# Attention sums three tiles behind, heads taken out first, early attention weights in PSUM

### What does this kernel compute?

```python
qkv = jnp.einsum('bnm,fm->bnf', x, Wqkv).reshape(b, n, 16, 24)
q, k, v = qkv[..., :8], qkv[..., 8:16], qkv[..., 16:]
scores = jnp.einsum('bnhd,bngd->bnhg', q, k) / 8.0
attn = jax.nn.softmax(scores, axis=-1)
s = jnp.einsum('bnhg,bngd->bnhd', attn, v).reshape(b, n, -1) @ Wproj.T + bproj
...
for e in range(8):
    h = jax.nn.relu(xn @ w1[e] + b1[e])
    h = jax.nn.relu(h @ w2[e] + b2[e])
    out = out + cw[..., e:e + 1] * (h @ w3[e] + b3[e])
x = x + s * silu(out)
```

### What does the change do?

- G1 is 14 in place of 16. The attention weights of the first G1 tiles are written to and read from PSUM banks 4 and 5, not SBUF; their score sums share bank 3.
- Sums over heads run three tiles behind the projection of q, k and v for all tiles (before: three for the first 19, then two), all in bank 7. In the tiles of four in which VectorE takes heads out, it does so ahead of the tile's product, and TensorE sums and projects after the first expert step.
- On VectorE the maxima of the tiles summed on TensorE come first in the next tile; on TensorE their sums and transposes back come later in the tile.
- Expert outputs have six buffers in place of four; GpSimd scatters the outputs of the tile before ahead of its weighing.
- Layer-1 means of a chunk are written to bank 7.
- The tile loop runs one tile longer, and the gates of the end are spread over the last three tiles.

```diff
-G1 = 16
+G1 = 14
...
-        return [n for n in range(NTILE) if n + (3 if n < G1 + 3 else 2) == g]
+        return [n for n in range(NTILE) if n + 3 == g]
...
-        return {NTILE: range(0, 3), NTILE + 1: range(3, 7), NTILE + 2: range(7, NB)}.get(g, ())
+        return {NTILE + 1: range(0, 4), NTILE + 2: range(4, 8), NTILE + 3: range(8, NB)}.get(g, ())
...
-        y2 = [part(P) for _ in range(4)]
+        y2 = [wm[:, k // 2, k % 2, :] for k in range(6)]
...
+        def weights_of(g):
+
+            return banks[4 + g % 2][:, 0:H * H] if g < G1 else A[g % 2]
...
             for g in range(G1, NTILE):
-                weigh_v(g)
-                while sent <= min(steps(g)[-1] - 2 if steps(g) else NT2 - 1, NT2 - 1):
+                while sent <= (steps(g - 1)[-1] - 2 if steps(g - 1) else -1):
                     scatter2(sent)
                     sent += 1
+                weigh_v(g)
+            while sent < NT2:
+                scatter2(sent)
+                sent += 1
...
-                av_(A[g % 2], S[g % 2], ACT.Exp, scale=0.125).then_inc(b_a.sem, 1)
+                av_(weights_of(g), S[g % 2], ACT.Exp, scale=0.125).then_inc(b_a.sem, 1)
...
             def weigh_v(g):
...
-                a_b = A[g % 2].rearrange("p (h g) -> p g h", h=H).unsqueeze(3).to_broadcast([P, H, H, HD])
+                a_b = weights_of(g).rearrange("p (h g) -> p g h", h=H).unsqueeze(3).to_broadcast([P, H, H, HD])
...
-                v.tensor_tensor(oT1, banks[heads_bank(i)][:, :], rdT, ALU.mult).then_inc(b_oT.sem, 1)
+                v.tensor_tensor(oT1, banks[7][:, :], rdT, ALU.mult).then_inc(b_oT.sem, 1)
...
# VectorE
             def tile1(g):
 
+                if G1 < g <= NTILE and on_pe(g - 1):
+                    maxima(g - 1)
+                    less_maxima(g - 1)
+                for i in range(NB):
+                    if g == i * TB + TB + 3:
+                        heads_out(i)
                 if g < NTILE:
                     product(g)
...
-                    if g == i * TB + TB + 2 + late(i):
-                        heads_out(i)
-                if 1 <= g <= NTILE and on_pe(g - 1):
+                if 1 <= g <= G1:
                     maxima(g - 1)
                     less_maxima(g - 1)
...
# TensorE
             def rows_T3(k):
                 pe.wait_ge(d_x[k % NX2], (k // NX2 + 1) * 16)
+                if k in (1, 2):
+                    pe.wait_ge(b_avv.sem, b_avv.at(G1 - 3 + k, 1))
...
             def tile1(g):
                 if g + 1 < NTILE:
                     qkv1(g + 1)
-                for n in summed_in(g):
-                    sum_heads(n)
-                if g < NTILE and on_pe(g):
+                if g <= G1 + TB or g % TB != 3:
+                    for n in summed_in(g):
+                        sum_heads(n)
+                if g < G1:
                     sum_parts(g)
+                    parts_back(g)
                 for k in steps(g)[:1]:
                     expert_step(k)
-                if g < NTILE and on_pe(g):
-                    parts_back(g)
+                if g > G1 + TB and g % TB == 3:
+                    for n in summed_in(g):
+                        sum_heads(n)
+                if G1 <= g < NTILE and on_pe(g):
+                    sum_parts(g)
                 for i in range(NB):
                     if g == i * TB + TB + 1 + late(i):
                         inverses_T(i)
+                    if g == i * TB + TB + 3:
+                        project(i)
                 for k in steps(g)[1:]:
                     expert_step(k)
-                for i in range(NB):
-                    if g == i * TB + TB + 2 + late(i):
-                        project(i)
+                if G1 <= g < NTILE and on_pe(g):
+                    parts_back(g)
```

More of the change, by code:

```diff
@@ L115, in summed_in @@
     def summed_in(g):
-        return [n for n in range(NTILE) if n + (3 if n < G1 + 3 else 2) == g]
+        return [n for n in range(NTILE) if n + 3 == g]
     def gates(g):
-        return {NTILE: range(0, 3), NTILE + 1: range(3, 7), NTILE + 2: range(7, NB)}.get(g, ())
-    def heads_bank(i):
-        return 5 if i == 1 else 7
+        return {NTILE + 1: range(0, 4), NTILE + 2: range(4, 8), NTILE + 3: range(8, NB)}.get(g, ())
     ctx = ExitStack()
@@ L339, in two_layers @@
         d_w = [sem(f"d_w{u}") for u in range(NW2)]
-        d_sc = [sem(f"d_sc{u}") for u in range(4)]
+        d_sc = [sem(f"d_sc{u}") for u in range(6)]
         d_T = signal("d_T")
@@ L446, in load_rows @@
                 if k >= NX2:
-                    sp.wait_ge(d_sc[(k - NX2) % 4], ((k - NX2) // 4 + 1) * 16)
+                    sp.wait_ge(d_sc[(k - NX2) % 6], ((k - NX2) // 6 + 1) * 16)
                 sp.dma_start(x2s[k % NX2], xs2_v[k]).then_inc(d_x[k % NX2], 16)
@@ L468, in _ @@
                     load_rows(k + 4)
-            for u in range(4):
-                sp.wait_ge(d_sc[u], len(range(u, NT2, 4)) * 16)
+            for u in range(6):
+                sp.wait_ge(d_sc[u], len(range(u, NT2, 6)) * 16)
             for c in range(NX):
@@ L556, in scatter2 @@
                 pool.sem_inc(pool_turn, 1)
-                nc.gpsimd.indirect_dma_start(gs2, bass.IndirectOffsetOnAxis(x2s[k % NX2][:, P:P + 1].bitcast(i32), 0), y2[k % 4], None,
-                                             bounds_check=ntok - 1, oob_is_err=False).then_inc(d_sc[k % 4], 16)
+                nc.gpsimd.indirect_dma_start(gs2, bass.IndirectOffsetOnAxis(x2s[k % NX2][:, P:P + 1].bitcast(i32), 0), y2[k % 6], None,
+                                             bounds_check=ntok - 1, oob_is_err=False).then_inc(d_sc[k % 6], 16)
             row_weights()
@@ L734, in copy_parts @@
                 act.wait_ge(b_racc.sem, b_racc.at(sums_on_pe(g), 0))
-                av_(Rs[g % 2], banks[3 + g % 2 if g < G1 else 0][:, 0:2 * P], ACT.Copy).then_inc(b_rcp.sem, 1)
+                av_(Rs[g % 2], banks[3 if g < G1 else 0][:, 0:2 * P], ACT.Copy).then_inc(b_rcp.sem, 1)
             def spread_rd(i):
@@ L762, in tile1 @@
                     expert_step(k)
+                if G1 <= g < NTILE and on_pe(g):
+                    copy_parts(g)
                 for i in range(NB):
@@ L767, in tile1 @@
                         copy_rd(i)
+                    if g == i * TB + TB + 3:
+                        copy_s(i)
                 for k in steps(g)[1:]:
@@ L771, in tile1 @@
                     exps(g)
-                for i in range(NB):
-                    if g == i * TB + TB + 2 + late(i):
-                        copy_s(i)
             def tanh1(i):
@@ L786, in _ @@
             copy_kv(0)
-            for g in range(NTILE + 3):
+            for g in range(NTILE + 4):
                 tile1(g)
@@ L805, in stats, with mean_var @@
                     v.bn_stats(st_all[:, t, :], x_all[:, t, :])
-            def mean_var(t0, t1):
+            def mean_var(t0, t1, means=None):
                 me, qe, mo, qo = (st_all[:, t0:t1, n] for n in (1, 2, 4, 5))
@@ L817, in mean_var @@
                 link(v.tensor_tensor(mean, me, mo, ALU.add))
-                link(v.tensor_scalar(mean, mean, 0.5, None, ALU.mult))
+                link(v.tensor_scalar(mean if means is None else means, mean, 0.5, None, ALU.mult))
             for c in range(NX):
@@ L1016, in stats1 @@
                 link(r)
-                mean_var(c * CH, (c + 1) * CH)
+                mean_var(c * CH, (c + 1) * CH, banks[7][:, c * CH:(c + 1) * CH])
                 dve.sem_inc(var2_ready, 1)
@@ L1023, in norms1 @@
                 link(v.reciprocal(rstd_all[:, t_], rstd_all[:, t_]))
-                v.scalar_tensor_tensor(nmr_all[:, t_], mv_all[:, t_, 0], -1.0, rstd_all[:, t_], ALU.mult, ALU.mult).then_inc(norm_ready, 1)
+                v.scalar_tensor_tensor(nmr_all[:, t_], banks[7][:, t_], -1.0, rstd_all[:, t_], ALU.mult, ALU.mult).then_inc(norm_ready, 1)
             gated_s(0)
@@ L1060, in denominators @@
                 dve.wait_ge(b_a.sem, b_a.at(g, 1))
-                own_at["den"] = own.add(v.tensor_reduce(den[:, g % TB * H:(g % TB + 1) * H], A[g % 2].rearrange("p (h g) -> p h g", h=H), X, ALU.add))
+                own_at["den"] = own.add(v.tensor_reduce(den[:, g % TB * H:(g % TB + 1) * H], weights_of(g).rearrange("p (h g) -> p h g", h=H), X, ALU.add))
             def weigh_v(g):
@@ L1079, in heads_out @@
                 dve.wait_ge(b_os.sem, b_os.at(i * TB, TB))
-                v.tensor_tensor(oT1, banks[heads_bank(i)][:, :], rdT, ALU.mult).then_inc(b_oT.sem, 1)
+                v.tensor_tensor(oT1, banks[7][:, :], rdT, ALU.mult).then_inc(b_oT.sem, 1)
             def weigh_second(k):
                 dve.wait_ge(d_ya.sem, d_ya.at(k, 1))
-                if k >= 4:
-                    dve.wait_ge(d_sc[k % 4], k // 4 * 16)
-                v.scalar_tensor_tensor(y2[k % 4], banks[3 + k % 3][:, 2 * P:3 * P], x2s[k % NX2][:, P + 2:P + 3], ya[k % 2], ALU.mult, ALU.add).then_inc(d_y.sem, 1)
+                if k >= 6:
+                    dve.wait_ge(d_sc[k % 6], k // 6 * 16)
```

(7 more changed lines are left out.)

### What did one profiled run look like?

The page is one execution under the profiler, slowest core; times in us unless marked ns, Lnnn a source line. Parts: engine busy times, 40 slices in busy tenths (PEclk is TensorE's granted clock), DMA queues, the critical chain, the costliest instruction groups (busy, mean ns, idle before and its releaser), DMA issues.

```text
span 1104.9 us, 21652 instructions
## 1 busy us (share of the span) xinstructions
PE 905.9 (82%) x6507; PEld 787.5 (71%) x6508; DVE 792.5 (72%) x1524; ACT 495.5 (45%) x1439; POOL 567.8 (51%) x397
## 2 busy tenths in 40 slices
PE   0759999799999999954854888699998999988951
PEld 0335555499999999953833777588888888888840
DVE  6737777556666666649758999577777887777865
ACT  1326666443434343424611222355655656655622
POOL 0164555112222222233203888477787788887785
PEclk9889999899999999985556999799999999999975
DMA  9999000001111111124002111345545455545246
GB/s 255 233 222 134 26 26 29 15 26 37 36 36 33 36 31 32 36 67 98 1 0 79 38 43 39 77 116 139 135 132 147 130 139 150 142 128 147 77 116 189
DMA packets 117992, 98.67 MB, mean 89 GB/s; under 512 B 12121, under 2 KB 111333, under 8 KB 117920
## 3 DMA queue, kind: packets, MB, share of 16 engines
q1 hardware_dynamic: 108608, 80.84, 30.9%
q0 software_dynamic: 9312, 16.94, 4.9%
HBM read 65.76 MB, written 34.26 MB: 91 GB/s over the span
## 4 chain that ended last, share of the span: by engine, by line
PE 54%; POOL 11%; issue 11%; DVE 9%; DMA 7%; ACT 3%; SPq 3%; POOLq 0%; DVEq 0%; ACTq 0%
PE bank L1337 12%; PE bank L1348 11%; POOL xs L552 7%; PE bank L1458 5%; PE bank L1291 4%; PE bank L1292 4%; DMA gs<-work 3%; PE bank L1271 3%; DMA xs<-work 2%; PE bank L1398 2%; PE bank L1390 2%; DVE bank L1048 2%; POOL gs L557 2%; PE bank L1384 2%; SPq L420 2%
## 5 line engine op out<-in xcount | busy, mean ns | idle before, releaser
L534 POOL TENSOR_TENSOR work<-work 128x2048 f32<-128x2048 f32 x48 | 195.6, 4075 | 62.4 <-ACT work L724 42.5
L517 POOL DMA_INDIRECT gs<-work x72 | 71.1, 987 | 200.6 <-DVE work L971 196.4
L1458 PEld LDWEIGHTS bank<-ident,work 128*128 128x128 f32 x1024 | 117.7, 144 | 54.3 <-issue 37.1
L1458 PE MATMUL bank<-ident,work 128*128 128x128 f32 x1024 | 126.5, 278 | 29.8 <-DVE work L1080 21.4
L1041 DVE TENSOR_TENSOR work<-bank,work 128x2048 f32<-128x2048 f32 x64 | 146.0, 2282 | 0.2 <-ACT work L730 0.2
L1337 PE MATMUL bank<-work 128*128 128x128 f32 x1152 | 142.1, 277 | 0.0
L1348 PE MATMUL bank<-wts,work 128*128 x1152 | 140.2, 275 | 0.0
L1337 PEld LDWEIGHTS bank<-work 128*128 128x128 f32 x1152 | 136.3, 194 | 0.0
L1348 PEld LDWEIGHTS bank<-wts,work 128*128 128x128 f32 x1152 | 134.2, 192 | 0.0
L552 POOL DMA_INDIRECT xs<-wts,pos_i x64 | 82.9, 1295 | 37.7 <-issue 19.2
L557 POOL DMA_INDIRECT gs<-work x91 | 90.8, 998 | 21.0 <-issue 18.8
(11 more groups left out here) (216 smaller groups left out, 1864.4 us busy)
## 6 DMA issues: line engine op xcount, KB each, us to landing
work<-in_wl SPq DMA_DIRECT2D x182, 193.5 KB, 2.6
wts<-gs SPq DMA_DIRECT2D x16, 512.0 KB, 7.0
xs<-work SPq DMA_DIRECT2D x13, 458.5 KB, 13.7
work<-xs SPq DMA_DIRECT2D x91, 65.5 KB, 2.5
xs<-work SPq DMA_DIRECT2D x8, 580.5 KB, 12.7
work<-xs SPq DMA_DIRECT2D x72, 64.5 KB, 1.8
x_all<-in_x SPq DMA_DIRECT2D x8, 512.0 KB, 7.3
out<-x_all SPq DMA_DIRECT2D x16, 256.0 KB, 2.3
```

The source lines that it names most:

```text
L534: nc.gpsimd.tensor_tensor(av[g % 2].rearrange("p (g h d) -> p g h d", g=H, h=H), a_b, v_b, ALU.mult).then_inc(b_avp.sem, 1)
L1458: last = mm(banks[heads_bank(i)][:, t * P:(t + 1) * P], av[n % 2][:, g * P:(g + 1) * P], ident[:, :], is_transpose=True, start=(g == 0), s ...
```

### How fast was the old version?

| what | before |
| --- | --- |
| median of 3 runs | 1104.72 us (1101.75 to 1105.89) |
| profiled execution, its time / its span | 1106.7 / 1104.9 us |
| PE, DVE, ACT, POOL busy | 82%, 72%, 45%, 51% |
| PE busy in 600-650, 650-700, 700-750 us | 44.25, 35.16, 44.62 us |
| PE busy in 750-1050 us, in six stretches of 50 us | 47.31, 44.77, 46.46, 47.78, 45.10, 45.58 us |
| DVE / POOL busy in 900-950 us | 38.41 / 41.25 us |
| PE busy in the last 55 us | 16.93 us |

### What was expected?

Layer 1's tiles were taken as bound first by GpSimd's 64 row scatters before the expert steps, then by TensorE. From 1104.7 us, -19 (start), -14 (TensorE's waits) and +1 (end) gave 1073 us, range 1057 to 1092.

### Did it help?

Run time stayed within half a per cent, up by 0.22%.

The change made no gain, it cost 0.2%: 1107.03 us (median of 11 runs, 1105.41 to 1108.94) against 1103.7 us for the kernel before, timed beside it (1101.75 to 1105.89). The ratio is 1.0022, 95% interval 1.0013 to 1.0031. The profiled execution has a span of 1106.1 us (before 1104.9 us).

A forecast was written before the change was run, and what follows sets the result against it.

The forecast's parts named there:

- the second term: Layer 1's tiles after the start, TensorE the limit: cutting its waits for heads and expert output gives -14 us of 25.
- The way to slower that I had named: Scatters stay stretched, start stays at 701 us, two extra end tiles with new waits cost 10 us: 1115 us; slower 0.05.
- The start: Before layer 1's expert steps: row scatters lose their stretch, two early tiles fewer; start moves from 701 to about 682 us, -19 us.
- The end: After the last expert step: two more tiles left, but earlier output gather and one gate fewer behind last heads; 0 to +3 us.

### Why was the prediction wrong?

**The main cause.** The change moved the score sums of the one tile in four that is summed on TensorE behind the first expert step, their transposes back to the end of TensorE's tile, and put their maxima first in VectorE's next tile. VectorE then stood 4.1 us in each of 11 such tiles, with a product of 2.3 us waiting behind that needed none of it, and afterwards TensorE ran behind VectorE: its waits for expert outputs rose from 7 to 51 us. The expert stage, from the first row transpose of the expert steps to the end of the last expert product, grew from 351.8 to 375.4 us. With the maxima alone put back behind the product it took 352.5 us and the kernel 1090.5 us beside 1110.5 us for the kernel before; with the sums alone put back early, 353.9 us and 1091.4 us beside the same; with both, 348.9 us and 1081.4 us beside 1107.2 us. Without the two moved orders, then, the rest of the change makes the kernel some 26 us faster than before.

**The step that failed** is the second term, "I count -14 us of the 25". It took two waits of TensorE by name, 17.3 us for heads taken out and 7.4 us for expert outputs, and counted what goes when heads come first, the projection one step later and the outputs get six buffers. No row led from the 25 us to the 14, and only GpSimd was weighed as the next limit (4.075 us and twice 1.3 us are 6.7 us per tile, not 6.8). The two moved orders, in the same diff, got no price, though they join a fixed order on one engine to a fixed order on another. In place of -14 us the stage measured +23.6 us. And even with both orders back, where heads first, sums three behind and six buffers remain, the stage is 2.9 us shorter than before, not 14: TensorE's wait for heads is gone from it, but its wait for expert outputs is 27 us where it was 7 us. The two named waits together did not shrink; one took the place of the other.

The way to slower that I had named was scatters that stay stretched, two extra tiles at the end and new waits from sums three tiles behind. Of these only the end came true. The scatters lost their stretch, and though GpSimd did wait 73 us for the sums three tiles behind, it still waited 61 to 66 us for them with either or both orders put back, when the stage was about as short as before.

**The start was right in cause and too small in size.** I expected the row scatters to lose a stretch of 21 us and the first expert rows to come 19 us earlier. The scatters lost 21.4 us, and with the early attention weights alone put back into SBUF the mean scatter went from 0.96 to 1.28 us and the kernel up by some 22 us, so this cause is shown. The start moved by 32.7 us because about 11 us more came from the normalisation, where a 128x8 instruction of VectorE fell from a median of 2.18 to 0.17 us when its means came from PSUM. I had the lines of that edit in the diff and gave them no term. That these 11 us are due to this edit is read from the two traces; it was not run alone.

**The end was mis-sized.** I counted 0 to +3 us: two more attention tiles are left behind the last expert step, but the outputs are read back earlier and one gate fewer stands behind the last heads. It measured +10.3 us, and all of it lies ahead of the first gate on VectorE, which begins 16.9 us behind the last expert product before and 27.2 us after; from there to the end both kernels take 35.2 us. Before:

```profile
1069.68 0.70 DVE L1093 SCALAR_TENSOR_TENSOR bank<-bank,wts 128x512 f32<-128x512 f32 x1 [8.54 <-ACT bank L783]
```

After:

```profile
1070.89 0.70 DVE L1099 SCALAR_TENSOR_TENSOR bank<-bank,wts 128x512 f32<-128x512 f32 x1 [3.49 <-ACT bank L789]
```

The read-back of the outputs did begin 5.6 us earlier, at 1059.1 us, but VectorE was in its attention tiles until 1067 us. GpSimd's last weighing ends 27.7 us behind the last product (before 14.7 us): five weighings of 4.1 us begin behind it, where it was two before, and five scatters in place of four. With the first gates alone moved one tile ahead the end was 2.4 us shorter, so the place of the gates is a small part. That the attention tiles left over are the rest is argued from the traces, not isolated: 60 us or more lay behind the last product in every run with 14 early tiles.

Summed: -32.7 + 23.6 + 10.3 = +1.2 us of span. That the kernel came out level is a coincidence of these sizes.

### What carries over to other kernels?

When a diff reorders two engines that hand work to each other, write down for each hand-over where the maker stands in its tile and where the taker stands in its own; a result made last and taken first stops the taker for the rest of the maker's tile, and whatever independent work stands behind it is late as well. Put independent work ahead of such a wait, or the maker early: either alone was enough here. And read a wait in a profile as an upper bound on what its removal gives: here 17.3 us of one wait went, and 20 us more of the next hand-over's came.

### What did the runs show of the hardware?

A tiny VectorE instruction with both sources in SBUF can wait for a long GpSimd one: 128x8 took 2.18 us in the median beside GpSimd additions of 2.35 us, and 0.17 us with one source in PSUM. The additions then met another 128x8 instruction with two SBUF sources, whose mean rose from 0.26 to 0.55 us. The other way round, GpSimd's issue of an indirect DMA took up to 2.69 us (2.92 us in the run with the weights back in SBUF) where 0.96 us is its median, when VectorE was in a 128x2048 product of two SBUF sources; with one source in PSUM the longest was 1.05 us. The Trainium skill, "SBUF — State Buffer", section "Who interferes with whom", says that a VectorE instruction with two SBUF inputs contends with a GpSimd instruction that reads SBUF. The 2.18 and 0.17 us agree. The same section reports a probe in which VectorE's `tensor_tensor` did not stall a DMA, as its `tensor_copy` did; for these indirect DMAs, which take their row positions from SBUF, the measurement says otherwise, by 20 us over 64 of them.
